# Expert blocks on TensorE: a loop over runs of two-tile blocks, with the counts advanced between matmuls

### What is the reference?

```python
x = x + gnn(layernorm(x), adj, ...)
h = layernorm(x)
gate_out = h @ gate_w + routing_bias
top_v, top_i = top_k(gate_out, 4)
chosen = one_hot(top_i, 16).sum(-2)
weights = softmax(where(chosen > 0, gate_out, -1e20)) * chosen
out = swiglu(h, sw1, sw2, sw3)
for e in range(16):
    out = out + swiglu(h, w1[e], w2[e], w3[e]) * weights[..., e:e+1]
x = x + out            # swiglu: a = x @ w1; (a * sigmoid(a) * (x @ w2)) @ w3
```

### Which lines change?

TensorE's loop over the experts, with an inner loop over the two-tile blocks of one, becomes a loop over the odd blocks. Ahead of each odd block, and once behind the last, one loop runs all two-tile blocks up to it, of however many experts. `count_two` and `count_odd` advance the digits, the ends and the next expert's count in register steps that stand one at a time between groups of matmuls; `leave` advances block, tile and expert ahead of the block's last wait for hl. Two registers hold what the first waits of a block compare against. VectorE also sums the number of odd blocks into one more word. The digits are packed six to a register.

```diff
@@ -67,6 +67,8 @@
     DIGIT = 5
     PER_WORD = 24 // DIGIT
     WORDS = cdiv(NE, PER_WORD)
+    PER_REG = 30 // DIGIT
+    REGS = cdiv(NE, PER_REG)
...
-        words = sb("words", [P, WORDS])
-        words_i = sb("words_i", [1, WORDS], I32)
+        words = sb("words", [P, WORDS + 1])
+        words_i = sb("words_i", [1, WORDS + 1], I32)
...
-                link(dve.tensor_reduce(words[:, :], digit[:, :, :], AX.X, ALU.add))
+                dve.tensor_reduce(words[:, WORDS:WORDS + 1], odd[:, :], AX.X, ALU.add)
+                link(dve.tensor_reduce(words[:, 0:WORDS], digit[:, :, :], AX.X, ALU.add))
...
@@ -1220,31 +1223,35 @@
                     transpose_norm(t)
 
-            def up(g, c, n):
+            def up(c, n, m, whole=None):
                 r, at = CHUNKS[c], AT[c]
-                for m, (bank, done) in enumerate(((A_BANK, gate_done), (B_BANK, up_done))):
-                    terms = [(w, x, k) for w, x in ((WH, xTh), (WL, xTh), (WH, xTl)) for k in range(KD)]
-                    for s, (w, x, k) in enumerate(terms):
-                        if c == 0 and m == 0 and s == 2 * KD:
-                            pe.wait_ge(xT_ready, g * KD + KD)
-                        o = at + (m * KD + k) * r
-                        last = pe.matmul(ps[bank[c % 2]][0:r, 0:n], w[:, o:o + r], x[:, k, 0:n],
-                                         start=(s == 0), stop=(s == len(terms) - 1))
-                    last.then_inc(done, 1)
-            def down(g, c, size, n):
+                bank, done = ((A_BANK, gate_done), (B_BANK, up_done))[m]
+                terms = [(w, x, k) for w, x in ((WH, xTh), (WL, xTh), (WH, xTl)) for k in range(KD)]
+                for s, (w, x, k) in enumerate(terms):
+                    if whole is not None and s == 2 * KD:
+                        pe.wait_ge(xT_ready, whole)
+                    o = at + (m * KD + k) * r
+                    last = pe.matmul(ps[bank[c % 2]][0:r, 0:n], w[:, o:o + r], x[:, k, 0:n],
+                                     start=(s == 0), stop=(s == len(terms) - 1))
+                last.then_inc(done, 1)
+            def down_hh(g, c, size, n):
                 r, o = CHUNKS[c], AT[c] + 2 * KD * CHUNKS[c]
-                tiles = [(Y_BANK[q], q * P, min((q + 1) * P, n)) for q in range(size)]
                 pe.wait_ge(hh_ready, g * NC + (c + 1))
-                for y, a, b in tiles:
+                for q in range(size):
+                    a, b = q * P, min((q + 1) * P, n)
                     for s, w in enumerate((WL, WH)):
-                        pe.matmul(ps[y][0:b - a, 0:D], hh[0:r, c % 2, a:b], w[0:r, o:o + D],
+                        pe.matmul(ps[Y_BANK[q]][0:b - a, 0:D], hh[0:r, c % 2, a:b], w[0:r, o:o + D],
                                   start=(c == 0 and s == 0), stop=False)
-                pe.wait_ge(hl_ready, g * NC + (c + 1))
-                for y, a, b in tiles:
-                    last = pe.matmul(ps[y][0:b - a, 0:D], hl[0:r, c % 2, a:b], WH[0:r, o:o + D],
+            def down_hl(c, size, n):
+                r, o = CHUNKS[c], AT[c] + 2 * KD * CHUNKS[c]
+                for q in range(size):
+                    a, b = q * P, min((q + 1) * P, n)
+                    last = pe.matmul(ps[Y_BANK[q]][0:b - a, 0:D], hl[0:r, c % 2, a:b], WH[0:r, o:o + D],
                                      start=False, stop=(c == NC - 1))
                 last.then_inc(down_done, 1)
@@ -1285,15 +1292,26 @@
             ROUTING = {0: transpose_mid, 1: middle, 2: gate_late, 3: positions}
-            def compute(g, t, size, e, next_rows, loaded, n=None):
+            def compute(g, t, size, e, next_rows, loaded, n=None, count=None, leave=None):
                 n = n or size * P
                 first = isinstance(g, int) and g == 0
                 take_x = TAKE_X_FIRST if first else TAKE_X
-                pe.wait_ge(xTh_ready, g * KD + KD)
                 for c in range(NC + LAG):
-                    if c < NC:
+                    if c == 0 and count is None:
+                        pe.wait_ge(xTh_ready, g * KD + KD)
+                        if e is not None:
+                            low_wait(pe, e, 0)
+                        up(0, n, 0, g * KD + KD)
+                        up(0, n, 1)
+                    elif c == 0:
+                        pe.wait_ge(xTh_ready, x_split_at)
+                        pe.wait_ge(low_dve, first_low_at)
+                        up(0, n, 0, x_split_at)
+                        g, t, e = g(), t(), e()
+                        up(0, n, 1)
+                    elif c < NC:
                         if e is not None:
                             low_wait(pe, e, c)
                         if c == 1 and first:
@@ -1302,13 +1320,17 @@
                         if c >= 2:
                             pe.wait_ge(h_done, g * NC + (c - 1))
-                        up(g, c, n)
+                        up(c, n, 0)
+                        if count is not None:
+                            count(c, 0)
+                        up(c, n, 1)
+                    if count is not None:
+                        count(c, 1)
                     if first and c in ROUTING:
                         ROUTING[c]()
                     if c == 3 and isinstance(g, int) and g == NSH - 2:
                         pe.wait_ge(counts_ready, 1)
-                        words_read.append([pe.alloc_register(f"pe_word{i}") for i in range(WORDS)])
-                        for i, w in enumerate(words_read[0]):
+                        for i, w in enumerate(words_now):
                             pe.reg_load(w, words_i[0:1, i:i + 1])
                     if c == LAG and first:
@@ -1317,7 +1339,15 @@
                         pe.wait_ge(y_taken, t)
                     if c >= LAG:
-                        down(g, c - LAG, size, n)
+                        down_hh(g, c - LAG, size, n)
+                        low_at = g * NC + (c - LAG + 1)
+                        if c == NC + LAG - 1 and leave is not None:
+                            low_at = pe.snap(low_at)
+                            leave()
+                        elif count is not None:
+                            count(c, 2)
+                        pe.wait_ge(hl_ready, low_at)
+                        down_hl(c - LAG, size, n)
                     if c == take_x[0]:
                         if loaded:
                             pe.wait_ge(x_loaded, g * 16 + 16 * (2 - NSH))
@@ -1330,51 +1360,139 @@
 
             pe.wait_ge(z_ready, NT)
-            words_read = []
+            words_now = [pe.alloc_register(f"pe_word{i}") for i in range(WORDS + 1)]
             for g, size in enumerate(SHARED):
                 last_own = g == NSH - 1
                 compute(g, sum(SHARED[:g]), size, 0 if g == 0 else None,
                         scattered_rows if last_own else own_rows(g + 1), last_own)
-            words, = words_read
-            block_no, tile_no = pe.alloc_register("pe_block"), pe.alloc_register("pe_tile")
-            digits, expert_no = pe.alloc_register("pe_digits"), pe.alloc_register("pe_expert")
-            kind, twos = pe.alloc_register("pe_kind"), pe.alloc_register("pe_twos")
+            block_no, tile_no, expert_no = (
+                pe.alloc_register("pe_block"), pe.alloc_register("pe_tile"), pe.alloc_register("pe_expert"))
+            x_split_at, first_low_at = pe.alloc_register("pe_x_split_at"), pe.alloc_register("pe_first_low_at")
+            digits = [pe.alloc_register(f"pe_digits{i}") for i in range(REGS)]
+            kind, even, part = pe.alloc_register("pe_kind"), pe.alloc_register("pe_even"), pe.alloc_register("pe_part")
+            twos_done, twos_to, twos_left = (
+                pe.alloc_register("pe_twos_done"), pe.alloc_register("pe_twos_to"), pe.alloc_register("pe_twos_left"))
+            ends, shift, lowest = pe.alloc_register("pe_ends"), pe.alloc_register("pe_shift"), pe.alloc_register("pe_lowest")
             pe.reg_mov(block_no, NSH)
             pe.reg_mov(tile_no, NT)
             pe.reg_mov(expert_no, 1)
-            def routed(size, n=None):
-                compute(pe.snap(block_no, min_val=NSH, max_val=NSH + MAX_ROUTED // 2),
-                        pe.snap(tile_no, min_val=NT, max_val=NT + MAX_ROUTED - size), size,
-                        pe.snap(expert_no, min_val=1, max_val=NEXP - 1), scattered_rows, True, n)
-                pe.reg_add(block_no, block_no, 1)
-                pe.reg_add(tile_no, tile_no, size)
-            whole = (1 << (DIGIT * PER_WORD)) - 1
-            with pe.Fori(0, WORDS):
-                pe.reg_mov(digits, words[0])
-                for i in range(WORDS - 1):
-                    pe.reg_mov(words[i], words[i + 1])
-                with pe.Fori(0, PER_WORD):
-                    digit_now = pe.snap(digits, min_val=0, max_val=whole)
-                    pe.reg_mov(kind, digit_now & 3)
-                    pe.reg_mov(twos, ((digit_now >> 2) & ((1 << (DIGIT - 2)) - 1)) + (digit_now & 1))
```

(119 more changed lines are left out.)

### What did one profiled run look like?

One profiled execution on the slowest core, in us unless ns is written; L12 is line 12 of the kernel. 1 busy time (PEld: TensorE's weight loads), 2 busy tenths in 40 slices (PEclk: granted clock), 3 DMA queues, 4 the chain that ended last, 5 costly groups with the idle time before them and its releaser, 6 DMA issues. The chain is left out here.

```text
span 973.1 us, 19558 instructions
## 1 busy us (share of the span) xinstructions
PE 894.3 (92%) x6356; PEld 866.3 (89%) x6356; DVE 583.3 (60%) x1197; ACT 464.4 (48%) x927; POOL 300.9 (31%) x238
## 2 busy tenths in 40 slices
PE   4999998999998989999799989999989998999993
PEld 4888887999998989999799989999989998989983
DVE  6276779854355554457545666474657776756561
ACT  3465234333354444456445555454645555645541
POOL 4000121077303122115420654132055523442351
PEclk9999999999999999999999999999998999999997
DMA  9990224033135152134623567262464656654222
GB/s 343 296 235 1 98 78 142 34 109 114 56 84 156 33 145 61 28 90 127 188 55 88 150 164 201 42 170 56 113 164 125 202 147 169 188 138 130 62 35 68
DMA packets 62901, 118.91 MB, mean 122 GB/s; under 512 B 7072, under 2 KB 36136, under 8 KB 62832
## 3 DMA queue, kind: packets, MB, share of 16 engines
q1 hardware_dynamic: 42224, 94.75, 33.0%
q0 software_dynamic: 9968, 12.61, 7.5%
q10 hardware_dynamic: 10672, 11.09, 3.7%
HBM read 93.49 MB, written 26.32 MB: 123 GB/s over the span
## 5 line engine op out<-in xcount | busy, mean ns | idle before, releaser
L1232 PE MATMUL bank<-xTh,w_high 128*128 128x256 f32 (+4 forms) x1144 | 260.0, 309 | 31.6 <-issue 29.1
L1017 DVE TENSOR_TENSOR hl<-hid,hh 128x256 fp32r<-128x256 f32 (+3 forms) x286 | 173.2, 606 | 159.6 <-ACT hh L649 159.5
L452 POOL TENSOR_TENSOR w_low<-stage,w_high 128x768 fp32r<-128x768 f32 x72 | 128.9, 1799 | 439.6 <-DVE xTl L859 314.1
L1232 PE MATMUL bank<-xTh,w_low 128*128 128x256 f32 (+4 forms) x1144 | 252.8, 303 | 0.0
L1232 PE MATMUL bank<-xTl,w_high 128*128 128x256 f32 (+4 forms) x1144 | 251.3, 301 | 0.5 <-DVE xTl L859 0.5
L649 ACT ACTIVATE hh<-hid 128x256 fp32r<-128x256 f32 (+3 forms) x286 | 130.8, 457 | 228.3 <-DVE hid L1027 121.9
L1232 PEld LDWEIGHTS bank<-xTh,w_high 128*128 128x128 f32 (+1 forms) x1144 | 182.5, 189 | 37.1 <-issue 33.7
L1027 DVE TENSOR_TENSOR hid<-hid,bank 128x256 f32<-128x256 f32 (+3 forms) x286 | 134.2, 469 | 126.2 <-PE bank L1232 123.3
L1232 PEld LDWEIGHTS bank<-xTh,w_low 128*128 128x128 f32 (+1 forms) x1144 | 187.5, 189 | 0.5
L1232 PEld LDWEIGHTS bank<-xTl,w_high 128*128 128x128 f32 (+1 forms) x1144 | 186.5, 189 | 1.3 <-DVE xTl L859 0.9
L1243 PE MATMUL bank<-w_low,hh 128*128 128x256 f32 (+1 forms) x682 | 177.2, 285 | 0.0
(11 more groups left out here) (160 smaller groups left out, 655.1 us busy)
## 6 DMA issues: line engine op xcount, KB each, us to landing
stage<-in_w_ffn SPq DMA_DIRECT2D x170, 384.0 KB, 3.3
expert_inputs<-fill SPq DMA_DIRECT2D x19, 546.0 KB, 13.5
xg<-expert_inputs ACTq DMA_DIRECT2D x23, 409.5 KB, 4.9
adj_sb<-in_adjT SPq DMA_DIRECT2D x1, 7744.0 KB, 24.0
stage<-in_w_ffn SPq DMA_DIRECT2D x17, 304.0 KB, 2.9
out<-token_sums SPq DMA_DIRECT2D x1, 1354.0 KB, 5.8
token_sums<-ysb ACTq DMA_DIRECT2D x3, 384.0 KB, 3.0
token_sums<-ysb,dest POOLq DMA_INDIRECT x51
```

Source lines behind the costliest of these rows:

```text
L452: pool.tensor_tensor(piece(WL, j), raw(e, j), piece(WH, j).bitcast(F32), ALU.subtract).then_inc(low_pool, 1)
L1017: dve.tensor_tensor(hl[0:r, c % 2, 0:n], hid[0:r, c % 2, 0:n], hh[0:r, c % 2, 0:n].bitcast(F32), ALU.subtract).then_inc(hl_ready, 1)
L1232: last = pe.matmul(ps[bank[c % 2]][0:r, 0:n], w[:, o:o + r], x[:, k, 0:n], start=(s == 0), stop=(s == len(terms) - 1))
```

### How fast was the old version?

| | |
|---|---|
| median of 3 runs | 976.61 us (976.24 to 982.36) |
| profiled execution, time | 975.16 us |
| profiled execution, span | 973.1 us |
| PE (TensorE matmul) busy | 894.3 us, 92% |
| PEld (TensorE weight load) busy | 866.3 us, 89% |
| DVE (VectorE) busy | 583.3 us, 60% |
| ACT (ScalarE) busy | 464.4 us, 48% |
| POOL (GpSimd) busy | 300.9 us, 31% |
| mean granted TensorE clock | 0.976 |

### Faster or slower?

Run time went down by 3.0%.

The changed kernel takes 947.62 us (median of 4 runs, 944.64 to 948.21); the kernel before took 976.42 us beside it (4 runs). The ratio is 0.970, 95% interval 0.9674 to 0.9725: 28.8 us less, twice what was forecast. The profiled execution took 947.08 us.

What follows compares the result with a forecast made beforehand. TensorE was taken to set the pace in the routed blocks, with 29.1 us of unexplained waits. Terms 9.0 + 3.4 + 1.5 + 1 - 1, about 14 us off 976.6, gave 962.5 us, range 954 to 971.

Steps and rivals of the forecast that it cites:

- removed branches and decoding together: Between experts on TensorE: the change removes register work and branches from the step, whose gaps were 0.83 to 3.86 us.
- Steps from a two-tile block to another expert: TensorE gaps: six to two-tile blocks fall to about 0.2 each, 9.0 us saved; two to odd blocks to 0.45, 3.4 us.
- Steps within an expert: TensorE gaps of 0.16 to 0.55 us between one expert's blocks; about 0.2 was taken as a plain back edge's cost.
- Steps out of an odd block: Seven TensorE gaps, 0.83 to 3.86 us: bring little, as a shorter gap lengthens the later wait; 1 us counted.
- its premise: Behind odd blocks: the last scatter follows the odd block's end, not the next block's start; 1 us counted for these steps.
- The clock: After the gap ahead of 595.89: one drop, half speed for some 3 us, should go, about 1.5 us saved.
- the longer setup: Ahead of the first routed block: 1 us counted against the gain.
- The rival: Between matmuls: some 30 register steps not hidden, 26 us over 22 blocks, about 988 us; slower by over 1% given 0.06.

### Why was the prediction wrong?

The direction was right and the size was not: 14 us were forecast, 28.8 came, and 947.6 us lies below the range that began at 954.

**The main cause.** A gap that no semaphore explains ("issue" idle in the profile) stood ahead of each of the 22 routed blocks. TensorE's sequencer did the register work and the branches between two blocks behind the last wait of a block, where only a few matmuls were left to cover them. The change moves nearly all of it in between matmuls, where it costs nothing, and removes the gaps at 19 of the 22: "issue" idle fell from 29.1 to 7.2 us, 21.9 of the 28.0 us of the span. With the loops left as changed and only the steps put back in one lump behind the last matmul, issue idle was 49.0 us and the kernel took 992.0 us. The Trainium skill ("Perfetto Trace Analysis", section "Sequencer Loop") says that a sequencer pushes engine instructions into a queue and starts executing a control instruction in microcode. By that rule control work is hidden as long as queued matmuls last, and these traces agree: some 24 steps a block cost nothing between matmuls, and some 30 in a lump behind the last matmul cost about 2 us.

**The loops.** The prediction took the gain to come from removed branches and decoding together. With the old loops and the decoding between matmuls the kernel took 953.3 us, 5.7 more than the changed one. That is the part of the layout, with the seven moves and adds that the old loops leave behind the last matmul; the place of the rest of the register work gives the rest.

**Steps from a two-tile block to another expert.** Forecast: 9.0 us for the six to a two-tile block and 3.4 for the two to an odd one. The mechanism was right and the terms a little small: 10.5 and 4.2 us, because the gap left was zero and not 0.2 or 0.45 us. That is 2.3 us more than forecast.

**Steps within an expert.** Their gaps of 0.16 to 0.55 us were taken as the floor that a plain back edge costs. They were no floor but the same late register work: they sum to 2.2 us before and to nothing after, and with the advance of the block, tile and expert numbers put back behind the last matmul, gaps of 0.2 to 0.4 us returned.

**Steps out of an odd block: the step that failed.** The prediction said that they "bring little", since VectorE's wait for the odd block's last scatter, and TensorE's stop for hl behind it, would grow by what the gap lost. It put them at 1 us. They gave about 9: their gaps fell by 6.8 us (11.03 to 4.23), and the four stops for hl in the blocks behind them, instead of growing, fell from 12.3 to 10.2 us, so that these four blocks took 3.5 us less. Only at the last block was the gap taken back, and there by an earlier wait for VectorE's hidden product: from the end of the odd block before it to TensorE's last matmul it took 26.6 us in every version, with gaps from none to 1.9 us, and the time from the block's start to the end of the span grew by 1.2 us.

The mechanism exists: with gaps of 2.2 us brought back behind the odd blocks, 15 us of issue idle cost only 3.9 us, and all the stops were gone. But its premise, that the scatter's landing follows the odd block's end alone, was wrong. In the kernel before, VectorE was released 23.6 to 25.0 us behind that end at those four blocks, in the changed kernel 22.0 to 22.8. With gaps of 1.2 to 1.4 us brought back there, three of the four releases moved back to 23.8 to 24.7 us, and the kernel took 953.9 us, 6.3 more than the changed one. Gaps of the old size were not swallowed there. Gaps of 0.2 to 0.45 us were: with the block, tile and expert numbers advanced late, the four stops fell to 6.9 us. These releases are from one trace for each version.

**The clock.** One drop to 1.2 GHz was forecast to go, worth 1.5 us. It did (25.92 to 24.44 us for that block), and a second one, behind the gap of 2.21 us, went as well: 1.4 us more that was left out.

**The costs.** 1 us was set against the gain for the longer setup. The gap ahead of the first routed block did grow by 1.5 us (1.36 to 2.88), but nothing was lost: that block ends 27.3 us behind the shared ones in both kernels, since a wait of 1.2 us for VectorE inside it went away. The rival, that the register steps between matmuls are not hidden, at 26 us, did not come about: no new issue idle stands inside a block.

**The sum.** The span lost 14.1 us more than the 13.9 that the forecast adds up to: 8.1 at the steps out of an odd block, 2.3 within an expert, 2.3 at the other steps between experts, 1.4 of clock and 0.9 of setup. A block behind the first odd one took 1.3 us less, two others 1.0 more together, and the part ahead of the routed blocks, which differs by that much among traces with the same setup, 1.2 more.

**What stays open.** What sets the scatter's landing: one took 7.8 us while the DMA engines moved 242 GB/s and one 3.8 at 34 GB/s, which points at the loads, but no run moved them alone. And why the first return from an odd block has a gap of some 4 us or more in every version. In the traces of the kernel before and of the changed one, the DMA queue that carries instructions begins a piece of 16 KB inside this gap (at 360.85 and 359.60 us; the trace doesn't say for which engine). After it one more comes at 363.27 us in the changed kernel, and none up to the last block in either. So a load of the loop's code is a possible reason. Neither was tried by itself.

### What carries over to other kernels?

Read "issue" idle at a block's start as sequencer work that stands behind the engine's last wait, and ask whether each step needs to stand there: ahead of that wait, or one at a time between matmuls, it was free. A small gap at a cheap transition is no floor unless something shows that it is one. Before a gain is struck out because a later wait "will take it back", check from what point in time that wait's releaser is fixed. Here it moved along, and the reasoning held for gaps of 0.4 and of 2.2 us and failed for those of 1.3.

### What did the runs show of the hardware?

- A register step on TensorE that nothing hides costs more than the 0.04 us read from GpSimd's sequencer: 9 more dependent steps (15 to 24) widened a gap from 1.42 to 2.25 us, 0.09 us each. Between matmuls, one or two at a time, they cost nothing.
- A gap of some 2 us often cost about 1.5 us more behind it, by half clock: two-tile blocks behind such gaps took 25.9 us in place of 24.4. With 14 gaps brought back behind two-tile blocks the mean granted clock was 0.962, against 0.982 in the changed kernel.
- More idle was not always more time: 22.3 us of issue idle went with 951.5 us, 16.5 us with 953.9, since a longer gap took the stop in the middle of the next block away (medians; the ranges of the two overlap).
- A scatter of one tile landed 3.8 us after its issue where the DMA engines moved 34 GB/s with it, and 7.8 us after it where they moved 242.
